# State-space stage: softplus from relu, a log and a sigmoid, without a GpSimd product and a VectorE clip

**Trace summary.** How to read it: one execution, slowest core, us unless ns; L and a number is a source line. 1 busy time by engine, 2 the same in 40 slices (tenths; PEclk the granted TensorE clock), 3 DMA queues, 4 the chain that set the end, 5 groups by cost and what they waited for, 6 DMA issues and landing times. The chain is left out here.

```text
span 3514.7 us, 49666 instructions
## 1 busy us (share of the span) xinstructions
PE 2880.8 (82%) x18383; PEld 1572.3 (45%) x18386; DVE 2727.0 (78%) x4601; ACT 1948.6 (55%) x3313; POOL 2093.7 (60%) x1175
## 2 busy tenths in 40 slices
PE   8968888666599459999999999999999999658633
PEld 3437787533477323344444444344443444234412
DVE  4566777755311229999999999999999999967598
ACT  2343344533111047678877788778877788425244
POOL 0015565322300308899999999999999999922100
PEclk9877888788699779999999999999999999979856
DMA  1000000000333234445444454444544444420000
GB/s 52 0 1 4 4 4 4 8 22 0 132 131 130 53 106 144 156 153 175 155 154 153 158 172 157 153 154 158 170 159 155 151 158 146 156 75 1 23 4 21
DMA packets 120573, 343.64 MB, mean 98 GB/s; under 512 B 14875, under 2 KB 45554, under 8 KB 119570
## 3 DMA queue, kind: packets, MB, share of 16 engines
q1 hardware_dynamic: 114450, 331.91, 27.9%
q0 software_dynamic: 3072, 6.00, 0.9%
q10 hardware_dynamic: 2816, 2.62, 0.2%
HBM read 328.21 MB, written 14.68 MB: 98 GB/s over the span
## 5 line engine op out<-in xcount | busy, mean ns | idle before, releaser
L2126 POOL TENSOR_TENSOR mb_h<-mb_h,mb_BC 128x1024 f32<-128x1024 f32 x512 | 1216.9, 2398 | 165.3 <-DVE mb_h L2418 165.1
L2418 DVE TENSOR_TENSOR_SCAN mb_h<-mb_dA,mb_bx 128x512 f32<-128x512 f32 x1024 | 1187.8, 1201 | 18.4 <-ACT mb_dA L2281 18.4
L2514 PE MATMUL mb_y<-mb_h,ident 128*128 128x512 f32 x2048 | 951.4, 606 | 115.2 <-POOL mb_h L2126 115.1
L2281 ACT ACTIVATE mb_dA<-mb_delta,mb_A 128x511 f32<-128x511 f32 x1024 | 659.5, 712 | 180.7 <-DVE mb_h L2418 177.3
L2514 PEld LDWEIGHTS mb_y<-mb_h,ident 128*128 128x128 f32 x2048 | 374.2, 191 | 655.1 <-issue 394.4
L2414 DVE TENSOR_TENSOR mb_bx<-mb_du,mb_BC 128x512 f32<-128x512 f32 x1024 | 650.1, 680 | 1.9 <-ACT mb_du L2225 1.9
L250 PE MATMUL mb_p<-mb_xT,mb_in_w 128*128 128x512 f32 x512 | 238.1, 609 | 19.9 <-ACT mb_sz L2185 13.8
L250 PE MATMUL mb_p<-mb_upad,mb_convd 128*128 128x512 f32 x512 | 225.0, 592 | 0.8 <-ACT mb_upad L2173 0.8
L1830 DVE TENSOR_TENSOR me_h<-me_s,me_p 128x320 f32<-128x320 f32 x64 | 31.2, 487 | 219.8 <-ACT me_s L1807 219.8
L756 POOL COPY rs_vs<-rw_v 128x256 f32<-128x256 f32 x16 | 9.4, 585 | 301.3 <-PEq L81 237.5
L1784 POOL DMA_INDIRECT me_y<-expert_results,slot x32 | 30.9, 966 | 257.7 <-DMA expert_results<-me_oe 248.2
(11 more groups left out here) (452 smaller groups left out, 5518.2 us busy)
## 6 DMA issues: line engine op xcount, KB each, us to landing
mb_BC<-mamba_BC SPq DMA_DIRECT2D x256, 1024.0 KB, 5.2
me_W<-in_L_ffn_W SPq DMA_DIRECT2D x24, 1024.0 KB, 9.2
mb_in_w<-in_L_attn_in_proj_w SPq DMA_DIRECT2D x4, 1024.0 KB, 4.9
mb_convd<-in_mamba_taps SPq DMA_DIRECT2D x4, 1024.0 KB, 7.3
expert_rows<-me_zero SPq DMA_DIRECT2D x1, 2560.0 KB, 10.6
x<-in_x SPq DMA_DIRECT2D x4, 512.0 KB, 5.6
me_xe<-expert_rows SPq DMA_DIRECT2D x8, 256.0 KB, 10.6
expert_results<-me_oe ACTq DMA_DIRECT2D x8, 256.0 KB, 7.5
```

The lines of the kernel that those rows point to most:

```text
L2126: tt(hk, hk, buffer(k, it)[:, 1, :, :], ALU.mult).then_inc(*pos(f"hc_{k}{part}"))
L2281: i = av(dA[k % 2][:, c, s, 1:], delta[:, it % 2, mc, 1:], ACT.Exp, scale=A[:, MC * layer(it) + mc, n:n + 1])
L2418: nc.vector.tensor_tensor_scan(h[k % NBUF][:, c, s, :], dA[k % 2][:, c, s, :], bx[s][:, :], 0.0, ALU.mult, ALU.add).then_inc(*dvs(f"sc{s}_ ...
L2514: i = mm(ybank[c][:, :], m.ident[:, :], h[k % NBUF][:, c, s, :], start=False, stop=e == HALF - 1 and s == SU - 1)
```

**Starting point.**

| | before |
|---|---|
| median of 3 runs | 3507.62 us (3505.36 to 3519.59) |
| span of the profiled execution | 3514.7 us |
| DVE busy | 2727.0 us (78%) |
| PE busy | 2880.8 us (82%) |
| POOL busy | 2093.7 us (60%) |
| ACT busy | 1948.6 us (55%) |

**Reference program.**

```python
dt = proj[..., :DT_RANK]
delta = jax.nn.softplus(dt @ dtw + dtb)
A = -jnp.exp(A_log)
def step(h, inp):
    d_t, b_t, c_t, u_t = inp
    dA = jnp.exp(d_t[..., None] * A)
    h = dA * h + (d_t * u_t)[..., None] * b_t[:, None, :]
    y = jnp.einsum('bdn,bn->bd', h, c_t)
```

**Change tried.** Softplus is written as twice a half: delta now holds the relu of half the argument, the log's part is halved, and the factor 2 moves into A and into the copy of du. The small part is no longer a polynomial but a sigmoid: ScalarE makes a full-size Relu (w) ahead of Exp behind unit 9, and one full-size Sigmoid behind unit 12 in place of Square and Identity on halves behind units 12 and 13. VectorE's clip and GpSimd's small_part are gone, and so is ScalarE's wait for the latter ahead of copy_u. The start of the stage, where VectorE does the first turn's products, changes in the same way and is cut here.

```diff
--- before.py
+++ after.py
@@ constants and signals @@
-SMALL = 2.0 ** -8
+SMALL = 2.0 ** -7
...
-        acf = signal("scalar_f", f"xT {each('u')} {each('v')} pr {each('d')} ze ln mx {each('z')}")
+        acf = signal("scalar_f", f"xT {each('u')} {each('v')} pr {each('d')} w ze ln mx {each('z')}")
...
-        acd, acy, pog = signal("scalar_d", "sh0 sq0 sh1 sq1 du0a du0b du1a du1b"), signal("scalar_y", "y0 y1"), signal("gate", "gate0 gate1")
+        acd, acy, pog = signal("scalar_d", "small du0a du0b du1a du1b"), signal("scalar_y", "y0 y1"), signal("gate", "gate0 gate1")
@@ GpSimd @@
-                def small_part(j, half):
-                    b = blocks(half)
-                    po.wait_ge(*acd.at(f"sq{half}", j))
-                    tt(poly[:, b, :], poly[:, b, :], z[:, b, :], ALU.mult).then_inc(*pof(f"pl{half}"))
-
                 def rate_sum(j, half, steps):
                     b = blocks(half)
-                    po.wait_ge(*pof.at(f"pl{half}", j))
+                    po.wait_ge(*acd.at("small", j))
                     po.wait_ge(*steps.at(f"ll{half}", j))
                     tt(delta[:, j % 2, b, :], lnv[:, b, :], poly[:, b, :], ALU.add).then_inc(*steps(f"dl{half}"))
...
-                        if it + 1 < TURNS and k == 12:
-                            small_part(it + 1, 0)
                         if it + 1 < TURNS and k == 13:
                             rate_sum(it + 1, 0, pof)
                         if it + 1 < TURNS and k == 14:
                             rate_input(it + 1, 0, pof)
-                        if it + 1 < TURNS and k == 15:
-                            small_part(it + 1, 1)
@@ ScalarE @@
                 def copy_u(j, c):
-                    if c == 0:
-                        a.wait_ge(*pof.at("pl1", j - 1))
...
-                        av(z[:, c, :], bank[1 - c % 2][:, :], ACT.Abs, bias=colj(j, c, DTB))
-                        av(delta[:, j % 2, c, :], bank[1 - c % 2][:, :], ACT.Relu, bias=colj(j, c, DTB)).then_inc(*acf(f"d{c}"))
+                        av(z[:, c, :], bank[1 - c % 2][:, :], ACT.Abs, scale=0.5, bias=colj(j, c, DTB))
+                        av(delta[:, j % 2, c, :], bank[1 - c % 2][:, :], ACT.Relu, scale=0.5, bias=colj(j, c, DTB)).then_inc(*acf(f"d{c}"))
 
                 def softplus2(j):
                     a.wait_ge(*acf.at("d3", j))
-                    av(z, z, ACT.Exp, scale=-1.0).then_inc(*acf("ze"))
+                    a.wait_ge(*acd.at("du1b", j - 1))
+                    av(full(poly), z, ACT.Relu, scale=2.0, bias=shift[:, 0:1]).then_inc(*acf("w"))
+                    a.wait_ge(*acf.at("w", j))
+                    av(z, z, ACT.Exp, scale=-2.0).then_inc(*acf("ze"))
...
-                    av(full(lnv), full(lnv), ACT.Relu, bias=shift[:, 0:1]).then_inc(*acf("mx"))
-
-                def softplus3(j, half):
-                    a.wait_ge(*dvf.at("zs", j))
-                    a.wait_ge(*acd.at("du1b", j - 1))
-                    square = poly[:, blocks(half), :]
-                    av(square, z[:, blocks(half), :], ACT.Square, scale=3.0 ** -0.5, bias=shift[:, 1:2]).then_inc(*acd(f"sh{half}"))
-                    a.wait_ge(*acd.at(f"sh{half}", j))
-                    av(square, square, ACT.Identity, bias=shift[:, 3:4]).then_inc(*acd(f"sq{half}"))
+                    av(full(lnv), full(lnv), ACT.Relu, scale=0.5, bias=shift[:, 1:2]).then_inc(*acf("mx"))
+
+                def softplus_small(j):
+                    a.wait_ge(*acf.at("w", j))
+                    av(full(poly), full(poly), ACT.Sigmoid, scale=-1.0, bias=shift[:, 3:4]).then_inc(*acd("small"))
...
-                        if more and k in (12, 13):
-                            softplus3(j, k - 12)
+                        if more and k == 12:
+                            softplus_small(j)
@@ VectorE @@
-                nc.vector.memset(shift[:, 0:1], -float(np.log1p(SMALL)))
-                nc.vector.memset(shift[:, 1:2], -(3.0 ** 0.5) / 4.0)
+                nc.vector.memset(shift[:, 0:1], math.log(SMALL))
+                nc.vector.memset(shift[:, 1:2], -SMALL / (2.0 + SMALL))
...
-                nc.vector.memset(shift[:, 3:4], 13.0 / 16.0)
-                tsc(full(A), full(A), -1.0, None, ALU.mult).then_inc(prepared, 1)
+                nc.vector.memset(shift[:, 3:4], math.log(SMALL / 2.0))
+                tsc(colv[:, :, DTB], colv[:, :, DTB], 0.5, None, ALU.mult)
+                tsc(full(A), full(A), -2.0, None, ALU.mult).then_inc(prepared, 1)
...
-                def clip(j):
-                    v.wait_ge(*acf.at("ln", j))
-                    tsc(z, z, SMALL, None, ALU.min).then_inc(*dvf("zs"))
...
-                        if more and k == 10:
-                            clip(j)
```

More of the change, by code:

```diff
@@ L5 @@
 import numpy as np
+import math
 import concourse.bass as bass
@@ L1946, in mamba @@
         pps = signal("tensor_s", "D0 " + " ".join(f"y{k}" for k in us[:HALF]) + " D1 " + " ".join(f"y{k}" for k in us[HALF:]))
-        acf = signal("scalar_f", f"xT {each('u')} {each('v')} pr {each('d')} ze ln mx {each('z')}")
+        acf = signal("scalar_f", f"xT {each('u')} {each('v')} pr {each('d')} w ze ln mx {each('z')}")
         acs, act_ = signal("scalar_s", per("dA")), signal("scalar_t", "res lnmean lnvar lnsqrt")
-        dvf, dvs = signal("vector_f", "zs"), signal("vector_s", per("bx0", "bx1", "sc0", "sc1"))
-        acd, acy, pog = signal("scalar_d", "sh0 sq0 sh1 sq1 du0a du0b du1a du1b"), signal("scalar_y", "y0 y1"), signal("gate", "gate0 gate1")
+        dvs = signal("vector_s", per("bx0", "bx1", "sc0", "sc1"))
+        acd, acy, pog = signal("scalar_d", "small du0a du0b du1a du1b"), signal("scalar_y", "y0 y1"), signal("gate", "gate0 gate1")
         dvt = signal("vector_t", "lnrstd")
-        pof, pol, pos, pot = signal("rate", "ll0 pl0 dl0 du0 pl1"), signal("rate_late", "ll1 dl1 du1"), signal("pool_s", per("hc")), signal("affine", "ln0 ln1 lw lb", B)
+        pof, pol, pos, pot = signal("rate", "ll0 dl0 du0"), signal("rate_late", "ll1 dl1 du1"), signal("pool_s", per("hc")), signal("affine", "ln0 ln1 lw lb", B)
         dve2, act2 = Steps(sem("mb_vector2"), "res " + LN_VECTOR), Steps(sem("mb_scalar2"), LN_SCALAR)
@@ L2224, in inputs @@
                         a.wait_ge(*dvs.at(f"bx1_{kb}{part}", tb))
-                        av(du[c][:, :], poly[:, half * CU + c, :], ACT.Copy).then_inc(*acd(f"du{half}{part}"))
+                        av(du[c][:, :], poly[:, half * CU + c, :], ACT.Copy, scale=2.0).then_inc(*acd(f"du{half}{part}"))
                 def copy_y(it, half):
@@ L2266, in _ @@
                 softplus_log(0)
-                softplus3(0, 0)
-                softplus3(0, 1)
+                softplus_small(0)
                 for it in range(TURNS):
@@ L2330, in _ @@
                 tt, stt, tsc = nc.vector.tensor_tensor, nc.vector.scalar_tensor_tensor, nc.vector.tensor_scalar
-                begin(v, dvf, dvs, dvt, dve2)
+                begin(v, dvs, dvt, dve2)
                 v.wait_ge(prepared, 2)
-                nc.vector.memset(shift[:, 0:1], -float(np.log1p(SMALL)))
-                nc.vector.memset(shift[:, 1:2], -(3.0 ** 0.5) / 4.0)
+                nc.vector.memset(shift[:, 0:1], math.log(SMALL))
+                nc.vector.memset(shift[:, 1:2], -SMALL / (2.0 + SMALL))
                 nc.vector.memset(shift[:, 2:3], LN_EPS)
-                nc.vector.memset(shift[:, 3:4], 13.0 / 16.0)
-                tsc(full(A), full(A), -1.0, None, ALU.mult).then_inc(prepared, 1)
+                nc.vector.memset(shift[:, 3:4], math.log(SMALL / 2.0))
+                tsc(colv[:, :, DTB], colv[:, :, DTB], 0.5, None, ALU.mult)
+                tsc(full(A), full(A), -2.0, None, ALU.mult).then_inc(prepared, 1)
                 v.wait_ge(prepared, 3)
-                def clip(j):
-                    v.wait_ge(*acf.at("ln", j))
-                    tsc(z, z, SMALL, None, ALU.min).then_inc(*dvf("zs"))
                 def last_gate():
@@ L2358, in first_rate @@
                 def first_rate():
-                    b, late = blocks(0), blocks(1)
+                    b = blocks(0)
                     v.wait_ge(*acf.at("mx", 0))
                     tt(lnv[:, b, :], lnv[:, b, :], delta[:, 0, b, :], ALU.add).then_inc(*pof("ll0"))
-                    v.wait_ge(*acd.at("sq0", 0))
-                    tt(poly[:, b, :], poly[:, b, :], z[:, b, :], ALU.mult).then_inc(*pof("pl0"))
-                    v.wait_ge(*pof.at("pl0", 0))
+                    v.wait_ge(*acd.at("small", 0))
+                    v.wait_ge(*pof.at("ll0", 0))
                     tt(delta[:, 0, b, :], lnv[:, b, :], poly[:, b, :], ALU.add).then_inc(*pof("dl0"))
@@ L2367, in first_rate @@
                     tt(poly[:, b, :], delta[:, 0, b, :], u[:, 0, b, :], ALU.mult).then_inc(*pof("du0"))
-                    v.wait_ge(*acd.at("sq1", 0))
-                    tt(poly[:, late, :], poly[:, late, :], z[:, late, :], ALU.mult).then_inc(*pof("pl1"))
                 def last_affine():
@@ L2396, in last_norm @@
```

(1 more changed line is left out.)

**Effect.** New time over old: 1.0126, so slower.

Six runs of the changed kernel have a median of 3558.69 us (3549.44 to 3570.6), six of the kernel before 3518.09 us (3505.36 to 3519.85). The ratio is 1.0126, with a 95% interval of 1.0105 to 1.0147: the change makes the kernel slower by about 1.3%.

What follows compares the result with a forecast made beforehand. A loop from VectorE's last scans through GpSimd, TensorE and ScalarE to unit 13's decay sets each turn; 3.0 us more over 15 turns, 45 us less a little slack, on 3507.6 gives 3548 us, 8 in 10 between 3522 and 3558.

Steps and rivals of the forecast that it cites:

- VectorE only looks like the limit: State-space stage: VectorE's only idle time, 11.7 us over fourteen turns, closes a loop; a shorter VectorE list only lengthens the wait.
- the loop runs through TensorE from the first sum of a turn to the sum of unit 7: TensorE, each turn: after waiting for ScalarE's copy of y it runs without a gap to unit 7's sum, releasing the next copy.
- ScalarE's part grows by a full Relu and a full sigmoid, less a half-size square and identity: ScalarE ahead of unit 13's decay: 2.00 us and about 2.00 added, 2.3 together taken away, 1.7 us more per turn.
- the sigmoid needs a table of its own: ScalarE, sigmoid between silu and exp: one table load more, 1.28 us, making 3.0 us per turn.
- a load at each change of function: ScalarE's trace, as the prediction read it: a table load of 1.28 us at each change of function.
- the products taken from GpSimd give nothing: GpSimd: its two products fall behind its last product of the turn or in front of a wait, and give nothing.
- The sum: State-space stage: 3.0 us more per turn over 15 turns, 45 us, less a little slack, giving 3548 us.
- less a little slack: First turns of the stage: a little taken off the 45 us, with no size of its own given.
- the base of that sum: Whole time of the kernel before, taken as 3507.6 us, to which the added time was summed.
- the upper bound of 3558 us: Whole time of the changed kernel: upper end of the range 3522 to 3558 us, held 8 times in 10.

**Why the prediction named the cause and missed the time.**

The main cause of the outcome: a turn of the state-space stage (one layer of one batch row, in 16 units) lasts as long as a loop through four engines, and the change made ScalarE's part of it 3.1 us longer, while the clip that it took from VectorE and the two products that it took from GpSimd lay almost wholly beside the loop. ScalarE's part, from its copy of y behind TensorE's sum of unit 7 to the decay of unit 13 that VectorE waits for, grew from 26.65 to 29.79 us, and every turn from 111.70 to 114.71 us. With the added Relu moved out of the loop and the sigmoid replaced by an Exp the turn was 111.23 us.

- That VectorE only looks like the limit, since a small wait for ScalarE's decay closes a loop: right, and shown. With the clip alone left out of the kernel before, the turn stayed where it was (111.69 us against 111.70), and VectorE's wait for the decay rose from 11.7 to 29.2 us over 14 turns.
- That the loop runs through TensorE from the first sum of a turn to the sum of unit 7: right, and shown. One convolution tap less took 3.42 us off TensorE there and 3.44 us off the turn.
- That ScalarE's part grows by a full Relu and a full sigmoid, less a half-size square and identity, 1.7 us: right, within 0.2 us. It grew by 3.14 us, 1.86 without the table load. Moving the Relu into the time in which ScalarE waited for TensorE gave back 2.06 us.
- That the sigmoid needs a table of its own, 1.28 us: right. The trace of the changed kernel has 16 such loads, and with Exp in its place, one load fewer between the silu and the decay, the turn fell by 1.44 us. Of this 1.41 us lie between the start of the small part and the decay: 1.28 of the load itself, 0.04 of gaps around it, and 0.09 by which, without a load between, the decay starts before the Exp ahead of it has ended. The Trainium skill, "ScalarE: Activation LUTs", section "What ACT_TABLE_LOAD costs", gives the same 1283 ns for the load and about 1380 ns of drain with it, 2.66 us per switch. The load's time agrees with the trace (1283 ns); the cost of one switch more was 1.44 us here, so the measurement decides. The prediction's reading of the trace, a load at each change of function, was too wide: none stands between the square and the identity, nor between the Ln and the Relu behind it.
- That the products taken from GpSimd give nothing: right but for about 0.15 us a turn. With ScalarE relieved of its added time the turn came out 0.47 us below that of the kernel before; 0.31 of this lie in ScalarE's part (26.34 us against 26.65) and 0.14 in TensorE's. In the kernel before, TensorE's second sum of a turn took 3.77 us: its second half began at 2211.85 us, when the GpSimd product that it needs had just ended (2211.80), the second one behind the small product. Without the small product ahead of it that sum took 3.60 us in the changed kernel. The products were not put back by themselves, so this share rests on the traces alone.
- The sum: 3.0 us per turn over 15 turns, 45 us, "less a little slack". The trace shows 42.7 us: 3.01 in each of 14 intervals and 0.56 in the first. The medians differ by 40.6 us, and the forecast of 3548 us was 40.4 us above the 3507.62 us that the sum began from. That these two agree within 0.2 us is partly luck: the interval of the ratio leaves room for 37 to 52 us.
- **The step that failed is the base of that sum**, 3507.62 us, with it the upper bound of 3558 us. The kernel before was taken as known from three runs that spread over 14 us. Six runs have a median of 3518.09 us, 10.5 above it, and the runs made beside the experiments spread from 3501.25 to 3524.07. The same added 40.6 us on that base is 3558.69 us, just outside the range. A range for an absolute time has to hold the scatter of the base as well as the doubt about the change; 10 us above the forecast did not leave room for both.

**What to carry to other kernels.**

Look for the short wait that comes back every turn, on the engine that looks busiest: 0.8 us of 112 was the sign that a loop through other engines sets the turn, and leaving out the clip alone showed that work taken from the busy engine bought only waiting. Follow that wait backwards until it comes round to the same engine, and price a change by what it adds or removes on that path; the same instruction put a few places earlier, into a wait of the path, was worth 2.06 us per turn. The rule of the Trainium skill, "ScalarE: Activation LUTs", section "Rules for kernel authors", to do all of one table set before switching, was worth 1.44 us a turn here, where the switch stands on that path; no run tried a switch beside it.

**What the runs showed of the hardware.**

In the profiled executions the scatter of the whole time does not lie in the stage that was changed. In seven profiles of seven kernels TensorE's first matmul of the stage began between 1234.6 and 1250.3 us, though the code of the stages ahead is the same in all of them, while within one execution the 14 later intervals from Exp to Exp differed by 0.06 us at most, and from the last turn's Exp to the end of the span it was 576.5 to 577.7 us. So a turn read from one trace settled differences of half a microsecond, 7 us over the stage, that a single whole time, with a spread of about 20 us, could not.
